# Slot-granular instead of item-granular edge records in a four-layer GNN kernel

### Which function is being tuned?

```python
x = _layernorm(x + _L0_gnn_ref(...))   # attention over in-edges, per edge type, 4 heads
x = _layernorm(x + _L1_gnn_ref(...))   # three stacked attention layers of this form:
    xs = (h @ Ws).reshape(N, H, C); alpha_s, alpha_d = sum(xs * a_s), sum(xd * a_d)
    e = leaky_relu(alpha_s[src] + alpha_d[dst])
    alpha = softmax of e over the edges with the same dst
    h = segment_sum(xs[src] * alpha, dst) + bias
x = _layernorm(x + _L2_gnn_ref(...))   # edge MLP on (x[src], edge_attr), mean over dst, node MLP
x = _layernorm(x + _L3_gnn_ref(...))   # deg**-0.5 * segment_sum(scaled[dst], src) @ weight.T, relu
```

### What was edited?

Each slot gets a record of four words (source position, tile, lift flag, source for the sum). Layer 0 still works by items, but writes the slot records: ScalarE copies a batch's four items to their places in a window of 16 slots, prefilled with padding, and the window goes to a start slot that is not rounded to items. Items of one tile that are not full are overwritten at their tail by the next tile's first slots. The middle layers and the last one run over these slots; the trip counts are computed from slots. A tile may then change inside a group of four slots: the `gat` layers look up the own part and the tile per slot, and the last column that still belongs to the group's first tile is found from a comparison. In the last layer, the matmul reads the scaled rows of each slot's tile directly. The number of turns of `gat` that also make edge parts and count sources goes from 13 to 12, with a little more in each. The edge MLP stays on items.

```diff
-HSTEP = 16
-HTURNS = 13
-EC2 = HTURNS * 4 * HSTEP
+HSTEP = 17
+HTURNS = 12
+RING = 4
+EC2 = HTURNS * RING * HSTEP
-CHUNKS, FIRST = (6, 5, 5, 5), (0, 6, 11, 16)
+CHUNKS, FIRST = (6, 6, 5, 5), (0, 6, 12, 17)
...
-    pos_d = dram("positions_of_sources", [P, GMAX * S], i32)
+    flat_d = dram("slot_records", [P, GMAX * S, FW], i32)
...
+                V.tensor_scalar(cntf[:, 2:3], dmax[:, :], float(S), None, ALU.max)
...
-                V.tensor_scalar(tripi[:, 2:3], totals[:, 0:1], float(4 * B - 1), float(4 * B * (HTURNS + 1)), ALU.add, ALU.max)
+                V.tensor_scalar(tripi[:, 2:3], totals[:, 2:3], float(RING * SLOTS - 1), float(RING * SLOTS * (HTURNS + 1)),
+                                ALU.add, ALU.max)
+                V.tensor_scalar(tripi[:, 3:4], totals[:, 2:3], float(U * S - 1), None, ALU.add)
...
-                V.tensor_scalar(trips[:, 1:2], tripi[:, 2:3], (4 * B).bit_length() - 1, None, ALU.arith_shift_right)
+                V.tensor_scalar(trips[:, 1:2], tripi[:, 2:3], (RING * SLOTS).bit_length() - 1, None, ALU.arith_shift_right)
+                V.tensor_scalar(trips[:, 2:3], tripi[:, 3:4], (U * S).bit_length() - 1, None, ALU.arith_shift_right)
...
                     def store(i, b):
 
-                        sp.wait_ge(pos_ok[b], i + 2)
+                        sp.wait_ge(win_ok[b], i + 1)
                         sp.sem_inc(gate_s, 1)
-                        sp.dma_start(pos_d[:, ds((i * U + b * B) * S, B * S)], posb[b][:, :]).then_inc(pos_out[b], 16)
+                        base = sp.value_load(spot[b][0:1, B:B + 1], min_val=0, max_val=(GMAX - PADI) * S)
+                        sp.dma_start(rec_d[:, ds(i * U + b * B, B), :], rec[b][:, :, :]).then_inc(slots_out[b], 16)
+                        sp.wait_ge(slots_out[1 - b], (i + b) * 32 + 32)
+                        sp.sem_inc(gate_s, 1)
+                        sp.dma_start(flat_d[:, ds(base, SLOTS), :], win[b][:, :, :]).then_inc(slots_out[b], 16)
...
                         act.wait_ge(shr_arg, k + 1)
                         A.activation(shrink[b][:, :, :, :], shrink_arg[:, :, :, :], ACT.Exp).then_inc(shr_ok, 1)
+                        act.wait_ge(slots_out[b], i * 32 + 32)
+                        act.sem_inc(gate_a, 1)
+                        at = [act.value_load(spot[b][0:1, u:u + 1], min_val=0, max_val=SLOTS - S) for u in range(B)]
+                        A.activation(flat(win[b][:, :, :]).bitcast(u16), flat(padw[:, :, :]).bitcast(u16), ACT.Copy)
+                        A.drain()
+                        for u in range(B):
+                            A.activation(flat(win[b][:, ds(at[u], S), :]).bitcast(u16), rec[b][:, u, 0:FW * S].bitcast(u16),
+                                         ACT.Copy)
+                            last = A.drain()
+                        last.then_inc(win_ok[b], 1)
...
@@ def gat, vector @@
+                            tiles = fl[b // PB][0:1, of(b), R_J].rearrange("p (u s) -> p u s", s=S)
+                            V.tensor_tensor(same[:, :, :], tiles, bc(tiles[:, :, 0], 2, S), ALU.is_equal)
+                            V.tensor_copy(lift[:, :, 1:SLOTS + 1], bc(fl[b // PB][:, of(b), R_LIFT].bitcast(fp32), 1, H))
...
+                            V.tensor_reduce(in_tile[:, :], same[:, :, :], AX.X, ALU.add)
...
-                            js = [dve.value_load(jl[b // 2][0:1, b % 2 * B + u, 0:1], min_val=0, max_val=NT) for u in range(B)]
+                            at = b % PB * SLOTS
+                            js = [dve.value_load(fl[b // PB][0:1, at + S * u, R_J:R_J + 1], min_val=0, max_val=NT)
+                                  for u in range(B)]
+                            ks = [dve.value_load(last_col[0:1, u:u + 1], min_val=1, max_val=S) for u in range(B)]
...
-                                V.tensor_copy(flat(acc1[:, ds(js[u], 1), :]), tot[b % 2][:, :, S * u + S])
+                                V.tensor_copy(flat(acc1[:, ds(js[u], 1), :]), tot[b % 2][:, :, ds(ks[u] + S * u, 1)].rearrange("p a c -> p (a c)"))
...
@@ last layer, tensor and vector @@
+                            pe.sem_inc(gate_pe, 1)
+                            js = [pe.value_load(rec[u][0:1, s, R_J:R_J + 1], min_val=0, max_val=NT) for s in range(S)]
+                            pe.sem_inc(tiles_read, 1)
                             for s in range(S):
-                                last = PE.matmul(psM[v][:, s * P:(s + 1) * P], same[v][:, s, :], scaled[v][:, :],
+                                last = PE.matmul(psM[v][:, s * P:(s + 1) * P], same[v][:, s, :], flat(h[:, ds(js[s], 1), :]),
                                                  start=True, stop=True)
...
-                                    j = dve.value_load(rec[u + w][0:1, R_J:R_J + 1], min_val=0, max_val=NT)
...
-                                    V.tensor_copy(scaled[w][:, :], flat(h[:, ds(j, 1), :])).then_inc(sc_ok, 1)
```

More of the change, by code:

```diff
@@ L42 @@
 PADI = 48
+PADF = 128
 RMAX = 160
@@ L49 @@
 REC = 20
-R_SRC, R_EID, R_SUM, R_ANY, R_J, R_IDX, R_TYPE = 0, S, 2 * S, 3 * S, 4 * S, REC, REC + S
+R_POS, R_J, R_LIFT, R_SUM, FW = 0, 1, 2, 3, 4
+R_EID, R_AT = FW * S, FW * S + 1
 BIG = 2e30
@@ L130, in gnn @@
         rhi = sb("rhi", [P, NT], bf16)
-        trips = sb("trips", [1, 2], i32)
+        trips = sb("trips", [1, 3], i32)
         iotaT = sb("iotaT", [P, T4])
@@ L141, in gnn @@
         spare = sb("spare", [P, 1])
+        padw = sb("padw", [P, SLOTS, FW], i32)
         slots = sb("slots", [NT, 1])
@@ L221, in gnn @@
             cnti = sb("cnti", [NT, 2], i32, ph)
[L222 to L225, removed]
+            cntf = sb("cntf", [NT, 3], fp32, ph)
+            ends = sb("ends", [NT, 3], fp32, ph)
+            starts = sb("starts", [NT, 3], fp32, ph)
+            sel_l = sb("sel_l", [NT, 6, P], fp32, ph)
             iq = sb("iq", [P, 2 * QG], fp32, ph)
@@ L242, in gnn @@
             padr = [sb(f"padr{half}", [P, PADI, REC], i32, ph) for half in range(2)]
-            totals = sb("totals", [1, 2], fp32, ph)
-            tripi = sb("tripi", [1, 3], i32, ph)
+            totals = sb("totals", [1, 3], fp32, ph)
+            tripi = sb("tripi", [1, 5], i32, ph)
             rounds = sb("rounds", [1, 2], i32, ph)
@@ L268, in gnn @@
             wps = pb("wps", [P, 512], fp32, ph)
-            padp = sb("padp", [P, PADI * S], i32, ph)
+            padp = sb("padp", [P, PADF, FW], i32, ph)
+            iotaP = sb("iotaP", [1, PADI], fp32, ph)
             early_out, pos_blank = sem("early_positions_stored"), sem("position_columns_blank")
@@ L318, in gnn @@
             xr_ok = sem("own_rows_copied")
-            NCONST = 20
+            NCONST = 21
             r0 = flat(rhs0[:, :, :])
@@ L419, in _ @@
                 G.iota(iotaI[:, :], [[S, IPC]], base=0, channel_multiplier=0,
+                       allow_small_or_imprecise_dtypes=True).then_inc(cst2, 1)
+                G.iota(iotaP[:, :], [[S, PADI]], base=0, channel_multiplier=0,
                        allow_small_or_imprecise_dtypes=True).then_inc(cst2, 1)
@@ L579, in _ @@
                 padf = [t[:, :, :].bitcast(fp32) for t in padr]
-                V.memset(padr[0][:, :, R_J:R_J + 1], NT)
-                V.tensor_copy(padf[0][:, :, R_SUM:R_SUM + S], trash[:, :].unsqueeze(2).to_broadcast([P, PADI, S]))
-                V.memset(padf[0][:, :, R_ANY:R_ANY + S], -BIG).then_inc(pads_ok, 1)
+                pads = padr[0][:, :, 0:FW * S].rearrange("p a (s w) -> p a s w", w=FW)
+                V.memset(pads[:, :, :, R_J], NT)
+                V.tensor_copy(pads.bitcast(fp32)[:, :, :, R_SUM], trash[:, :].unsqueeze(2).to_broadcast([P, PADI, S]))
+                V.tensor_scalar(padr[0][0:1, :, R_AT], iotaP[:, :], totals[:, 2:3], None, ALU.add).then_inc(pads_ok, 1)
                 V.memset(padr[1][:, :, 0:S], PADROW)
-                V.memset(padp[:, :], NT * P - 1)
+                for to, count in ((padp, PADF), (padw, SLOTS)):
+                    V.memset(to[:, :, R_POS], NT * P - 1)
+                    V.memset(to[:, :, R_J], NT)
+                    V.memset(to[:, :, R_LIFT], 0)
+                    V.tensor_copy(to[:, :, R_SUM].bitcast(fp32), trash[:, :].to_broadcast([P, count]))
                 V.memset(padf[1][:, :, S:S + S * T4], -BIG).then_inc(pads_ok, 1)
@@ L599, in choose @@
                     V.tensor_tensor(to[:, 4, :], iq[:, :], to[:, 4, :], ALU.is_equal)
+                    V.scalar_tensor_tensor(to[:, 5, :], iq[:, :], float(WIN), to[:, 5, :], ALU.mult, ALU.add)
                     if again:
@@ L613, in records @@
                     recf, rec0f = rec.bitcast(fp32), rec0.bitcast(fp32)
+                    words = rec[:, :, 0:FW * S].rearrange("p a (s w) -> p a s w", w=FW)
+                    sums_at = recf[:, :, 0:FW * S].rearrange("p a (s w) -> p a s w", w=FW)[:, :, :, R_SUM]
                     def items(t):
@@ L633, in records @@
                     V.scalar_tensor_tensor(t2[:, :, :], typf[:, :, :], 1.0, okq[:, :, :], ALU.add, ALU.mult)
```

(106 more changed lines are left out.)

104 lines of the change are left out of this document (48 added, 56 removed).

### What does the profiler show before the change?

The page is one execution under the profiler, slowest core; times in us unless marked ns, Lnnn a source line. Parts: engine busy times, 40 slices in busy tenths (PEclk is TensorE's granted clock), DMA queues, the critical chain, the costliest instruction groups (busy, mean ns, idle before and its releaser), DMA issues. The chain is left out here.

```text
span 9162.4 us, 81520 instructions
## 1 busy us (share of the span) xinstructions
PE 4635.8 (51%) x15032; PEld 2871.6 (31%) x15032; DVE 5552.0 (61%) x12293; ACT 1512.9 (17%) x2839; POOL 6244.5 (68%) x5810
## 2 busy tenths in 40 slices
PE   6288888733333333332333326777777743333332
PEld 5133333323333222222222223333333333333332
DVE  6399999867767466665566664555555244444443
ACT  1311111121111211111211112111111210000002
POOL 2566666547777477775677772777777278888884
PEclk9688888855555555555555555999999755555555
DMA  2433323444444344444444442555556134444435
GB/s 76 136 60 59 60 59 59 51 127 107 103 103 106 63 106 104 108 103 75 102 104 107 106 92 69 167 167 167 167 167 164 29 34 36 36 36 36 36 36 106
DMA packets 772600, 830.57 MB, mean 91 GB/s; under 512 B 383602, under 2 KB 603301, under 8 KB 771366
## 3 DMA queue, kind: packets, MB, share of 16 engines
q0 software_dynamic: 340464, 557.70, 32.1%
q1 hardware_dynamic: 432054, 272.00, 10.3%
HBM read 594.62 MB, written 234.61 MB: 91 GB/s over the span
## 5 line engine op out<-in xcount | busy, mean ns | idle before, releaser
L1718 POOL DMA_INDIRECT big<-table_layer,idx_L x2688 | 2588.7, 963 | 954.0 <-issue 818.3
L2353 POOL DMA_INDIRECT sums_by_source<-msg,to x896 | 1419.2, 1584 | 286.7 <-issue 237.3
L1737 PE MATMUL own_ps_L<-of_tile_L,big 50*128 50x4 f32 x1368 | 313.4, 350 | 2343.7 <-DVE fade_L L1819 2325.9
L942 POOL DMA_INDIRECT big<-table_layer,idx_L x912 | 950.0, 1042 | 479.6 <-issue 297.2
L1957 POOL DMA_INDIRECT big<-table_layer,from x904 | 879.8, 973 | 275.5 <-issue 267.2
L1737 PEld LDWEIGHTS own_ps_L<-of_tile_L,big 50*128 50x128 f32 x1368 | 303.2, 324 | 2427.8 <-issue 2409.5
L1988 PE MATMUL ps<-big,w 128*128 128x512 f32 x1792 | 862.7, 627 | 0.0
L1840 DVE TENSOR_TENSOR_SCAN big<-h,products_L 128x1122 f32<-128x1122 f32 x336 | 837.1, 2491 | 29.3 <-issue 2.8
L1005 PE MATMUL sums_L<-h,ident 128*128 128x512 f32 x1344 | 722.8, 688 | 159.7 <-DVE h L1087 159.7
L1729 PE MATMUL psH_L<-w,h 128*128 128x256 f32 x1638 | 703.8, 612 | 29.5 <-DMA h<-in_edges 29.5
L1834 DVE TENSOR_TENSOR products_L<-products_L,big 128x512 f32<-128x512 f32 x672 | 681.6, 1060 | 0.0
(11 more groups left out here) (417 smaller groups left out, 7618.9 us busy)
## 6 DMA issues: line engine op xcount, KB each, us to landing
hidden_edge_parts<-big SPq DMA_DIRECT2D x117, 640.0 KB
big<-table_layer,idx_L POOLq DMA_INDIRECT x3600
h<-in_edges SPq DMA_DIRECT2D x117, 320.0 KB
hidden_edge_parts<-big SPq DMA_DIRECT2D x39, 768.0 KB
h<-in_edges SPq DMA_DIRECT2D x42, 384.0 KB
table_layer<-xr SPq DMA_DIRECT2D x49, 298.0 KB
big<-table_layer,from POOLq DMA_INDIRECT x904
sums_by_source<-msg,to POOLq DMA_INDIRECT x896
```

The costliest lines, as they stand in the source:

```text
L942: G.indirect_dma_start(out=g[b][:, u, s, :], out_offset=None, in_=table, in_offset=bass.IndirectOffsetOnAxis(ap=at, axis=0)).then_inc(gath ...
L1718: G.indirect_dma_start(out=ring[b][:, s, :], out_offset=None, in_=tab1_d[l], in_offset=bass.IndirectOffsetOnAxis(ap=idx[q][:, at + s:at + ...
L1737: last = PE.matmul(own_ps[:, c * B:(c + 1) * B], own1T[:, c * P:(c + 1) * P], of_tile[b % 2][:, :], start=True, stop=True)
L2353: G.indirect_dma_start(out=sum_d[s], out_offset=bass.IndirectOffsetOnAxis(ap=to[u][:, s:s + 1], axis=0), in_=msg[u][:, s, :], in_offset=No ...
```

### How fast was the old version?

| quantity | value |
|---|---|
| time, median of 3 | 9163.48 us (9159.76 to 9166.07) |
| profiled execution, its own time | 9164.12 us |
| its span | 9162.4 us |
| mean granted TensorE clock | 0.68 |
| PE matmul busy | 4635.8 us (51%) |
| DVE busy | 5552.0 us (61%) |
| ACT busy | 1512.9 us (17%) |
| POOL busy | 6244.5 us (68%) |

### What did the forecast say?

GpSimd was taken to set the pace where the change acts, so time follows slots: 9163 - 241 (middle layers) - 150 (last layer) + 20 (layer 0) = 8792 us; predicted 8790 us, range 8725 to 8880.

### Faster or slower?

Faster: a run takes 3.9% less time than it did.

| quantity | before | after |
|---|---|---|
| time, median | 9158.98 us (9155.05 to 9166.07) | 8804.28 us (8799.6 to 8813.63) |
| ratio | | 0.9613, 95% interval 0.9603 to 0.9623 |
| span of the profiled execution | 9162.4 us | 8793.9 us |
| PE / DVE / ACT / POOL busy | 4635.8 / 5552.0 / 1512.9 / 6244.5 us | 4505.1 / 5332.9 / 1532.7 / 5875.4 us |

The change makes the kernel 3.9% faster, 354.7 us by the medians and 368.5 us between the two profiled spans.

What follows compares the result with a forecast made beforehand.

Steps and rivals of the forecast that it cites:

- the 241 of the forecast: Middle layers: one turn of 64 gathers at 1.256 us is 80 us, so three layers save 241 us.
- 797 to 803: Slots needed, estimated from a mean degree of 16 sorted into 49 tiles; 13 middle turns and 25 or 26 last-layer turns.
- The sum took 150 us: Last layer: saving used in the total, where two turns fewer give 122 us and three 183 us.
- 183 forecast for that case: Last layer: 25 turns instead of 28, three turns of 32 adds fewer, saving 183 us.
- The step that failed: Middle layers: new VectorE operations and register loads should fit in its 3.5 us wait per batch for gathered rows.
- the way to slower that was forecast: VectorE passes a 20 us batch by 3 us, layer 0's store chain adds 5 us: 9520 us; slower had chance 0.03.
- charged 20 us: Layer 0: tiny VectorE operations and ScalarE copies with drains cost 0.4 us in each of 56 batches, 20 us in all.
- priced at 61 us: Last layer: one turn of 32 adds at 1.90 us each costs 61 us.
- priced at 80 us: Middle layers: one turn of 64 gathers at 1.256 us each costs 80 us.

### Why was the prediction right, and where its terms were off?

The forecast was 8790 us in 8725 to 8880; 8804.28 was measured. The reasoning was that GpSimd's count of gathers and adds sets the time of the middle and last layers, that dropping the rounding to items takes 14 turns to 13 and 28 to 25 or 26, and that layer 0 pays a little for it.

**The main cause is the smaller number of turns, and that is shown.** With the last layer's three turns put back alone the kernel took 8983.98 us, 179.7 more, which is 96 adds at 1.87 us. With one turn put back in each middle layer as well, and most of the padding spread over 128 rows, it took 9207.26 us against 9161.05 for the kernel before: the whole gain is gone, and 46 us stay as the net price of the new work. Against the changed kernel with the same spread padding (8796.17) the three middle turns come to 231 us, near the 241 of the forecast. The DMA packets of the program fell from 772,600 to 651,116, but with the turns equal the new kernel is not faster.

**The number of slots was right.** 797 to 803 were estimated from the mean degree; it is 799, so 13 turns and 25.

**The last layer gave more than the middle of the forecast.** The sum took 150 us, halfway between 25 and 26 turns. It was 25, and the trace shows 1690.2 us of adds going to 1494.5, 195.7 less, against 183 forecast for that case. The turns give 180 of it. The other 16 are shorter adds: with 28 turns put back the changed kernel made the same 896 adds in 1674.5 us from first to last, at 1566 ns each against 1584 before. Why they are shorter, no run isolates. The matmul that now reads four tile numbers itself waits 3.3 us for each item (223.8 us at 67 items in 500 us), and the adds' pace doesn't notice it: VectorE still waits for GpSimd (248.8 us in that window).

**The middle layers gave less: 199 us in the trace, not 241.** The second and third gave what was forecast (1127.9 to 1048.6 us and 1127.7 to 1047.3 from first to last gather, 79 and 80 us). The first gave 51 (1150.3 to 1099.5). The step that failed is that the new VectorE operations and register loads of the middle layers should fit in VectorE's 3.5 us wait for gathered rows. That wait was read in the third middle layer. The first one also counts edge sources on VectorE, and its wait for rows was only 2.1 us a batch before (40.7 us in 19). Four more register loads in a row cost 2.4 us a batch (the gap went from 2.4 to 4.8 us) and the three small operations some 0.3 us (the wait for rows was 0.8 us without them, 0.5 with them). The two counting steps of the first layer, made wider by the change, went from 1.79 to 1.97 us as well. Loads and operations together fit in 3.4 us and not in 2.1, so in the first layer VectorE became the limit, at 21.1 us a batch against 20.5 before, and GpSimd waited 17 times for slot records. With the four loads taken away alone the kernel took 8771.83 us, 32 less, and that layer 1072.5 us; with the three operations taken away alone it took 8791.99 us, a difference not clear of noise, and that layer 1094.0. What is left of the 42 us is mostly two handovers between middle layers, 11.7 us longer together (93.1 to 99.5 and 75.6 to 80.9 us). This is the way to slower that was forecast, VectorE past the length of a batch, but by 0.6 us in one layer and not by 3 in all.

Why a load costs so much is seen in the sequencer's part of the trace: each is a TENSOR_LOAD of 0.30 us, a register operation of 0.18 and a check of 0.02, and with the gaps between them eight take 4.8 us, 0.6 each. By the Trainium skill, page "DMA: Bandwidth & Descriptors", section "Latency and other measured facts", a tensor_load has a floor of about 600 ns. The trace's 0.6 us for a whole load agrees with that in size, though the page's row names neither an engine nor a memory, and the record of the load itself is half as long. Before, four of them (2.4 us) were as long as the wait for ScalarE's exponential: in two batches looked at, the exponential's record ended at 2492.68 and 3499.84 us, and VectorE went on at 2492.93 and 3500.08, as the last load ended. So the first four were almost free, and the second four had nothing left to hide behind.

**Layer 0 was charged 20 us and took 9.3**, and 5.8 more at its handover. ScalarE's busy time rose from 77 to 99 us in 500, but VectorE, busy 460 of them, never waits for ScalarE in that window; its one wait for another engine is for TensorE, 16.6 us in all (20.0 before). No run takes the new work of this layer away, so the terms inside the 9.3 us stay open.

**The edge MLP, not in the forecast, took 7.1 us more** for the same 904 gathers. No run isolates this, and the cause stays open.

### What carries over to other kernels?

Count trips first: where one engine issues a fixed number of instructions for each unit of padding, the padding is the price. Here a turn of the last layer was priced at 61 us and measured 59.9 when three were put back; a middle turn was priced at 80 us, and 79 and 80 came off in the two layers where GpSimd stayed the limit. Then check the slack of every engine that gets new work in every stage that runs the code, not in one: a wait of 3.4 us in one layer was 2.1 us in its sister. Several register loads in a row are worth counting at 0.6 us each, and are free only while another wait covers them.

### What did the runs show of the hardware?

An indirect gather in which all 128 partitions read the same row is much slower than one with 128 different rows, though GpSimd issues both at the same 0.95 us. VectorE got the rows of 16 such gathers every 26 to 28 us, waiting up to 7.4 us for them; with 128 rows it used 16 every 19.2 to 19.8 us and did not wait. The DMA engines were 93% busy at 42 GB/s with one row and 20% busy at 55 with 128. With six such batches at the end of each of three layers, spreading the rows of most of them, 73 slots in each layer, took 100 us off in all (9307.10 against 9207.26 us), 7.3 us for 16 slots. The changed kernel has two such batches at the end of each layer. There 9 slots a layer were spread, and the 8 us that this took off are not clear of noise. A trip count rounded up by one more turn costs more than its share of the turns for that reason. Why one row is slow, these runs don't tell.
